# Turning a pair's sums with two transpositions, where two products with a merging matrix did it

### What is the reference?

```python
def gcn(h, W, b):
    m = (h @ W)[src] * norm[:, None]
    return jax.ops.segment_sum(m, dst, num_segments=N) + b
h_nuc = jax.nn.elu(gcn(X[:, :32], W_nuc, b_nuc))
h_surf = jax.nn.elu(gcn(X[:, 32:], W_surf, b_surf))
h_fused = jnp.concatenate([h_nuc, h_surf], axis=1)
return jax.nn.softmax(gcn(h_fused, W_fuse, b_fuse), axis=1)
...
message = node_features[source]
y = _mlp3(message, WM1, bM1, WM2, bM2, WM3, bM3)
z = jax.ops.segment_sum(y, destination, num_segments=node_features.shape[0])
return _mlp3(jnp.concatenate([node_features, z], axis=-1), WU1, bU1, WU2, bU2, WU3, bU3)
...
x = _layernorm(x + _L0_gnn_ref(x, edge_index, batch0, ...), axis=-1)
x = _layernorm(x + _L1_gnn_ref(x, edge_index, ...), axis=-1)
```

### What does the change do?

`sums_t` is transposed by two full 128 by 128 transpositions, so a PSUM row holds a node's 64 high and 64 low sums, 256 columns per pair in place of 128. VectorE then takes the high half and, behind a wait of its own, adds the low half. The power of two moves from the merging matrix to the scale of ScalarE's copy, read from a column of `scales`; `stack` and `merge` go.

```diff
-        stack = sb("stack", [P, F], F32)
-        scales = sb("scales", [P, 2], F32)
+        scales = sb("scales", [P, 3], F32)
...
+                chain.link(nc.vector.tensor_scalar(bits[:, 5:6], bits[:, 2:3], -14.0 * EXP1, None, ALU.add))
...
-                chain.link(nc.vector.tensor_copy(scales[:, :], self.ps_pow[:, 0:2]))
-                nc.vector.tensor_scalar(merge[:, :], stack[:, :], scales[:, 1:2], None, ALU.mult)
+                chain.link(nc.vector.tensor_copy(scales[:, :], self.ps_pow[:, 0:3]))
...
+        def halves(turned):
+
+            whole = turned[:, 0:2 * P].rearrange("p (a f) -> p a f", f=2 * F)
+            return whole[:, :, 0:F], whole[:, :, F:2 * F]
...
# Finish.shift (stage 2)
-                    nc.vector.tensor_tensor(part, Hf[:, own, :], sums.rearrange("p (a f) -> p a f", f=F),
-                                            ALU.add).then_inc(added, 1)
+                    high, low = halves(sums)
+                    chain.link(nc.vector.tensor_tensor(part, Hf[:, own, :], high, ALU.add))
+                    nc.vector.tensor_tensor(part, part, low, ALU.add).then_inc(added, 1)
...
-        def merge_parts(to, sums_t):
+        def turn_parts(to, sums_t):
 
             for c in range(2):
-                mm = nc.tensor.matmul(to[:, F * c:F * c + F], sums_t[:, P * c:P * c + P], merge[:, :], start=True,
-                                      stop=True)
+                mm = nc.tensor.transpose(to[:, P * c:P * c + P], sums_t[:, P * c:P * c + P], ident[:, :])
             return mm
...
# stage 1, VectorE
-                            add_pair(pair, ps_node[:, 0:2 * F], True).then_inc(added, 1)
+                            high, low = halves(ps_node)
+                            nc.vector.tensor_tensor(pair_rows(pair), pair_rows(pair), high, ALU.add) \
+                                .then_inc(half_added, 1)
+                            dve.wait_ge(half_added, e + 1)
+                            nc.vector.tensor_tensor(pair_rows(pair), pair_rows(pair), low, ALU.add).then_inc(added, 1)
...
# stage 1, ScalarE
-                            nc.scalar.activation(sums_t[:, e % 3, :], ps_out[:, 0:DP], ACT.Copy).then_inc(copied, 1)
+                            nc.scalar.activation(sums_t[:, e % 3, :], ps_out[:, 0:DP], ACT.Copy,
+                                                 scale=scales[:, 1:2]).then_inc(copied, 1)
...
# stage 3, VectorE
-                                add_pair(taken[e], sums, False).then_inc(added, 1)
+                                high, low = halves(sums)
+                                nc.vector.tensor_copy(pair_rows(taken[e]), high).then_inc(half_added, 1)
+                                dve.wait_ge(half_added, e + 1)
+                                nc.vector.tensor_tensor(pair_rows(taken[e]), pair_rows(taken[e]), low,
+                                                        ALU.add).then_inc(added, 1)
```

More of the change, by code:

```diff
@@ L209, in build @@
         iota_k = sb("iota_k", [P, P], F16)
-        stack = sb("stack", [P, F], F32)
-        scales = sb("scales", [P, 2], F32)
+        scales = sb("scales", [P, 3], F32)
         tops = sb("tops", [P, UNITS], F32)
         top = sb("top", [P, 1], F32)
-        bits = sb("bits", [1, 5], I32)
+        bits = sb("bits", [1, 6], I32)
         soft = sb("soft", [P, 3, 2, F], F32)
         soft_sums = sb("soft_sums", [P, 3, 4, 2], F32)
-        merge = sb("merge", [P, F], F32)
         flag = sb("flag", [1, 1], I32)
@@ L566, in _ @@
                         chain.link(nc.vector.tensor_scalar(ident[:, :], tri_i[:, 0:P], 0.0, None, ALU.is_equal))
-                        nc.vector.tensor_tensor(stack[:, :], ident[:, 0:F], ident[:, F:2 * F], ALU.add)
                         nc.vector.tensor_scalar(before[:, :], tri_i[:, 0:P], 0.0, None, ALU.is_lt)
@@ L756, in tensor @@
                 pe.wait_ge(self.powers, 1)
-                nc.tensor.matmul(self.ps_pow[:, 0:2], ones[0:1, :], bits[:, 3:5].bitcast(F32), start=True,
+                nc.tensor.matmul(self.ps_pow[:, 0:3], ones[0:1, :], bits[:, 3:6].bitcast(F32), start=True,
                                  stop=True).then_inc(self.sent, 1)
             def scalar(self, act):
-                act.wait_ge(self.step, 5)
+                act.wait_ge(self.step, 6)
                 for own in self.cuts:
@@ L809, in every_pair, with pair_rows, __init__ @@
                 body(NP // 3 * 3 + b, NP // 3, b)
[L811 to L817, removed]
-        class Finish:
[L822 to L826, removed]
+        def halves(turned):
+            whole = turned[:, 0:2 * P].rearrange("p (a f) -> p a f", f=2 * F)
+            return whole[:, :, 0:F], whole[:, :, F:2 * F]
+        def pair_rows(j):
+            return Hf[:, 2 * j:2 * j + 2, :]
+        class Finish:
+            B = 8
+            def __init__(self, turned):
+                self.A = 4 if turned else 3
+                tag = "_t" if turned else ""
+                self.shifted, self.exped = sem("shifted" + tag), sem("exped" + tag)
+                self.step_a, self.step_b = sem("step_a" + tag), sem("step_b" + tag)
             def exponent(self, act, t, b):
@@ L976, in first_sum @@
                 stored = [sem(f"counts_stored{b}") for b in range(3)]
-                summed, copied, merged, added = (
-                    sem("pair_" + n) for n in ("summed", "copied", "merged", "added"))
+                summed, copied, merged, half_added, added = (
+                    sem("pair_" + n) for n in ("summed", "copied", "merged", "half_added", "added"))
                 gather = Gather("_1", 0, ps_g)
@@ L1120, in copy_gathered @@
                                 nc.scalar.activation(sums_t[:, e % 3, :], gather.bank(b)[:, q % 2 * DP:q % 2 * DP + DP],
-                                                     ACT.Copy, scale=2.0 ** -UNIT).then_inc(copied, 1)
+                                                     ACT.Copy, scale=scales[:, 2:3]).then_inc(copied, 1)
                         def expand(j, what):
@@ L1183, in turn @@
                                 pe.wait_ge(added, e)
-                            merge_parts(ps_node, sums_t[:, e % 3, :]).then_inc(merged, 1)
+                            turn_parts(ps_node, sums_t[:, e % 3, :]).then_inc(merged, 1)
                         def free(b):
@@ L1236, in later_sum @@
                 loaded = [sem(f"counts_loaded{b}{tag}") for b in range(3)]
-                summed, copied, merged, added = (
-                    sem("pair_" + n + tag) for n in ("summed", "copied", "merged", "added"))
+                summed, copied, merged, half_added, added = (
+                    sem("pair_" + n + tag) for n in ("summed", "copied", "merged", "half_added", "added"))
                 parts = Parts(tag, ps_max, ps_pow, tables[nth])
@@ L1294, in turn @@
                                 pe.wait_ge(added, e - 1)
-                            merge_parts(ps_node[:, e % 2, :], sums_t[:, e % 3, :]).then_inc(merged, 1)
+                            turn_parts(ps_node[:, e % 2, :], sums_t[:, e % 3, :]).then_inc(merged, 1)
                         def free(b):
@@ L1327, in copy @@
                                 act.wait_ge(summed, t + 1)
-                                what, unit = ps_sum[:, t % 2, 0:DP], 1.0
+                                what, unit = ps_sum[:, t % 2, 0:DP], scales[:, 1:2]
                             else:
                                 act.wait_ge(gather.tiles_summed, gather.last_batch(q // 2) + 1)
-                                what, unit = gather.bank(q // 2)[:, q % 2 * DP:q % 2 * DP + DP], 2.0 ** -UNIT
+                                what, unit = gather.bank(q // 2)[:, q % 2 * DP:q % 2 * DP + DP], scales[:, 2:3]
                             if e >= 3:
@@ L1348, in take @@
                             dve.wait_ge(merged, e + 1)
-                            sums = ps_node[:, e % 2, 0:2 * F]
+                            sums = ps_node[:, e % 2, :]
                             if not finish:
@@ L1842, in build @@
         gcn_dense()
-        finish = Finish()
+        finish = Finish(True)
         with nc.If_ne(general, 0):
@@ L1846, in build @@
             general_sum("_g2", True)
-            finish.alone()
+            Finish(False).alone()
         with nc.Else():
```

### What did one profiled run look like?

How to read it: one execution, slowest core, us unless ns; L and a number is a source line. 1 busy time by engine, 2 the same in 40 slices (tenths; PEclk the granted TensorE clock), 3 DMA queues, 4 the chain that set the end, 5 groups by cost and what they waited for, 6 DMA issues and landing times. The chain is left out here.

```text
span 2090.9 us, 42386 instructions
## 1 busy us (share of the span) xinstructions
PE 1882.6 (90%) x17277; PEld 1657.6 (79%) x17277; DVE 1199.2 (57%) x2265; ACT 908.3 (43%) x1880; POOL 1154.9 (55%) x1115
## 2 busy tenths in 40 slices
PE   0139999999999999979999999995979999999996
PEld 0129999999999997767998898984769999999964
DVE  5779999999999994662435534445521111111158
ACT  6559999999999995640000000002210000000043
POOL 3256666666666660105777777760047777777510
PEclk9989999999999999989999999997989999999998
DMA  4335555555555553018877787850088787877402
GB/s 117 104 124 203 204 211 195 209 204 203 203 199 207 204 202 127 0 54 338 311 292 288 277 312 274 296 184 0 0 336 318 288 309 286 308 300 294 185 14 48
DMA packets 73836, 430.20 MB, mean 206 GB/s; under 512 B 33879, under 2 KB 38000, under 8 KB 58928
## 3 DMA queue, kind: packets, MB, share of 16 engines
q1 hardware_dynamic: 35600, 377.48, 46.0%
q0 software_dynamic: 35024, 40.44, 7.3%
q10 hardware_dynamic: 3024, 9.64, 1.1%
HBM read 289.40 MB, written 138.07 MB: 204 GB/s over the span
## 5 line engine op out<-in xcount | busy, mean ns | idle before, releaser
L903 POOL DMA_INDIRECT rows<-table_dram,row_idx x1032 | 1086.7, 1053 | 567.6 <-issue 296.2
L1309 PE MATMUL ps_sum<-region,HL 128*128 128x256 fp8e4 x7644 | 885.9, 275 | 10.1 <-DMA region<-counts_dram 5.1
L1309 PEld LDWEIGHTS ps_sum<-region,HL 128*128 128x128 f16 x7644 | 746.4, 99 | 96.6 <-DMA region<-counts_dram 5.3
L1175 PE MATMUL ps_out<-region,HL 128*128 128x256 fp8e4 x3822 | 623.1, 273 | 2.3 <-ACT sums_t L1112 1.8
L1158 ACT ACTIVATE region<-ps_cnt 128x392 uint16<-128x392 f32 x1248 | 608.2, 517 | 36.5 <-PE ps_cnt L1196 25.9
L1196 PE MATMUL ps_cnt<-hot_k,hot_l 128*128 128x196 bf16 x2496 | 562.5, 251 | 19.0 <-DVE hot_k L1056 16.4
L1175 PEld LDWEIGHTS ps_out<-region,HL 128*128 128x128 f16 x3822 | 355.4, 98 | 35.4 <-issue 6.7
L1334 ACT ACTIVATE sums_t<-ps_sum 128x256 f32<-128x256 f32 x78 | 29.9, 383 | 764.6 <-PE ps_sum L1309 720.4
L911 DVE TENSOR_TENSOR hot_g<-rel,iota_k 128x512 f16<-128x512 f16 x258 | 108.6, 423 | 328.3 <-PE ps_g L941 321.7
L1056 DVE TENSOR_TENSOR hot_k<-hot_b,weight 128x1600 bf16<-128x1600 bf16 x312 | 293.9, 982 | 0.0
L1196 PEld LDWEIGHTS ps_cnt<-hot_k,hot_l 128*128 128x128 bf16 x2496 | 247.4, 100 | 38.9 <-DVE hot_k L1056 14.2
(11 more groups left out here) (191 smaller groups left out, 1317.1 us busy)
## 6 DMA issues: line engine op xcount, KB each, us to landing
region<-counts_dram SPq DMA_DIRECT2D x76, 3136.0 KB
counts_dram<-region SPq DMA_DIRECT2D x39, 3136.0 KB, 10.1
rows<-table_dram,row_idx POOLq DMA_INDIRECT x1032
table_dram<-HL ACTq DMA_DIRECT2D x21, 448.0 KB, 7.5
out_dram<-X SPq DMA_DIRECT2D x13, 224.0 KB
region<-row_first_in SPq DMA_DIRECT2D x1, 832.0 KB, 4.7
region<-edge_rows_in,row_of POOLq DMA_INDIRECT x25, 3.7
region<-edge_rows_in SPq DMA_DIRECT2D x1, 345.0 KB
```

The lines of the kernel that those rows point to most:

```text
L903: nc.gpsimd.indirect_dma_start(out=rows[:, TB * k + i, :], out_offset=None, in_=self.table, in_offset=bass.IndirectOffsetOnAxis(ap=row_idx ...
L1175: mm = nc.tensor.matmul(ps_out[:, 0:DP], HL[:, h, :], counts8[buffer(j)][:, h, :], start=h == 0, stop=h == NB - 1, skip_group_check=True)
L1309: mm = nc.tensor.matmul(ps_sum[:, t % 2, 0:DP], HL[:, h, :], counts8[slot(t)][:, h, :], start=h == 0, stop=h == NB - 1)
```

### How fast was the old version?

| stretch, us | stage | TensorE | VectorE | ScalarE | GpSimd | mean TensorE clock |
|---|---|---|---|---|---|---|
| 120 to 400 | 1 | 260.08 | 270.53 | 260.08 | 175.00 | 0.98 |
| 400 to 770 | 1 | 369.03 | 359.15 | 351.97 | 243.15 | 1.00 |
| 1150 to 1350 | 2 | 196.31 | 88.78 | 13.21 | 147.41 | 0.98 |
| 1500 to 1900 | end of a dense layer, 3 | 388.09 | 58.76 | 23.27 | 271.19 | 0.98 |
| whole span | | 1882.6 | 1199.2 | 908.3 | 1154.9 | 0.973 |

### What did the forecast say?

TensorE was taken to bound stages 2 and 3 and to share stage 1 with VectorE. Stage 2's 12.7 us plus stage 3's 11 less stage 1's 2 gave about 22 us, 2067 us, range 2059 to 2079.

### Did it help?

New time over old: 0.9958, so close to no change.

The changed kernel took 2084.23 us (median of 20 runs, 2080.18 to 2087.41), the kernel before 2091.76 us in the runs taken with it. The ratio is 0.9958, 95% interval 0.995 to 0.9967: about 8.8 us gained by the ratio (the two medians lie 7.5 us apart). The change is faster, clear of the noise, but 22 us were forecast and the time lies above the stated range.

The account below looks back on a forecast made before the run.

Parts of the forecast that it names:

- The saving on a pair: All stages: two transpositions at 0.30 to 0.33 us replace merging products at 0.57 us, saving about 0.26 us of TensorE.
- ScalarE's scale in the copy costs nothing: ScalarE's copy: the added scale was counted as free, because the copies of gathered pairs have one already.
- 2 us of loss forecast: Stage 1: VectorE's additional adds outweigh what TensorE gives back, so the stage loses 2 us.
- VectorE as the engine that would take over: Stage 1, 400 to 770 us: second adds cost VectorE 9 us against 10.8 us idle, making it the limit.
- a us gained: Stage 1, 400 to 770 us: TensorE would give back 7 us, but VectorE limits the gain to a us or so.
- 4 us lost: Stage 1, 186 to 400 us: VectorE already sets the pace, so the additional adds cost about 4 us.
- 12.7 us forecast: Stage 2: TensorE's whole saving of 12.7 us was counted as gain.
- VectorE's slack: Stage 2: VectorE was taken to have slack, so the whole 12.7 us counted.
- 11 us forecast: Stage 3: of TensorE's 12.7 us saving, 11 us counted, as it catches up with the fetches near the end.
- The fetches: Stage 3: 344 fetches back to back at 1.25 us, 430 us, were taken as the next limit after TensorE.

### Why was the prediction wrong?

**The main cause.** The change saves TensorE 0.17 us a pair, 25 us over 147 pairs, and ends 8.8 us faster, where 22 us were forecast, because the engines that hand over around a pair's turn (the products that bring its sums to nodes by rows) took most of it back: TensorE waited 10.1 us more in stage 1, 4.0 in stage 2 and 2.7 in stage 3. Stage 1 lost most, as there the turn had covered ScalarE's copy of the one PSUM bank. There TensorE's wait for ScalarE's copy rose from 1.8 us (7 times) to 11.9 us (37 times), and the stage's sum products spanned 670.1 us against 669.6 us before. With six steps of TensorE free of sum products around the copy in place of two, and the copy issued earlier, the wait was 0.6 us and the stage 664.8 us. The prediction has no term for this wait.

**The saving on a pair was mis-sized: 0.26 us forecast, 0.17 us measured.** The prediction priced both forms by their busy time (0.57 and 0.30 to 0.33 us a pair). In these traces a matmul's record reaches into the next one's. From the start of the turn to the start of the next product it was 0.39 us before and 0.22 us after. The Trainium skill, *Perfetto Trace Analysis*, Identifying the Most-Contended Engine, says that matmul busy share is not a good measure of how close a kernel is to roofline, because pipelined instructions look smaller in the trace. Here, too, busy time misleads, but the records of a turn look larger: 0.56 us of record stand against 0.39 us of time. That alone takes 38 us of possible gain to 25, or 8.3 us for the 49 pairs of each stage.

**"ScalarE's scale in the copy costs nothing" was wrong.** The gathered pairs' copies had a scale before, but a constant; the change brings a column. The copy of 128 by 256 went from 0.39 to 0.48 us. In the kernel before with only the scale moved to the copy, the copy took 0.48 us and stage 1 grew by 3.8 us; in the changed kernel with the scale given to VectorE instead, the copy was back at 0.39 us, the wait for it fell from 11.9 to 8.5 us and stage 1 by 3.0 us. The Trainium skill, *ScalarE: Activation LUTs*, What ACT_TABLE_LOAD costs, gives about 93 ns for each pointer operand of one value per partition; the trace agrees with 0.09 us.

**Stage 1: 2 us of loss forecast, 0.5 to 0.8 us measured, for another reason.** The loss was near the forecast only by luck: the prediction named VectorE as the engine that would take over (and its own two terms, a us gained and 4 us lost, make 3 and not 2). VectorE does not: with the adds of the low half left out the stage took 670.6 us and the wait for the copy was still 11.9 us; with the wait gone as well, 664.8 us with the adds and 664.9 without. What takes over is the copy. Between the last product of one pair and the first of the next, TensorE has only a few of the products that build the count matrices, one turn and the products of gathered rows to issue; the turn got 0.17 us shorter and the copy 0.09 us longer, and 0.26 us in each of 38 hand-overs is 9.9 us, next to the 10.1 us by which the wait rose. With 8.3 us saved and 10.1 us more of waiting the stage should have grown by 1.8 us; it grew by 0.5 us from first to last product and 0.8 us from first to last copy (the clock was low for longer at the start of the stage before), and the rest wasn't traced. Emptying the wait gave back 5.3 us and not 8.3, so not all that the turn saves could be had in this stage.

**Stage 2: 12.7 us forecast, 4.6 us measured.** VectorE's slack was real on average, but not where a bank of gathered pairs ends: two or three pairs follow each other there, and each goes through VectorE's shift, ScalarE's exponential, ScalarE's copy and the turn. Each such stop of TensorE grew from 1.85 to 2.49 us. With the second add left out it was 2.16 us, so that add makes 0.33 us of it; in the kernel before with the column alone it was 1.94 us, so the longer copy makes 0.09 us. The 0.22 us left are near the 0.17 us by which the turn that covers the chain got shorter, which wasn't tested by itself. In all TensorE waited for the copies 16.1 us there against 12.1 us (total us, times, longest; before, then after):

```profile
PE ps_node L949 <- ACT sums_t L1334: 12.1, 6, 3.1
...
PE ps_node L949 <- ACT sums_t L1338: 16.1, 7, 3.8
```

8.3 less 4.0 is 4.3 us, near the 4.6 measured, but that closeness is weaker than it looks: in the kernel before with the column alone stage 2 took 3.3 us more than before, and its waits for the copies explain 0.4 us of that. TensorE's clock falls behind some of the stops and not behind others, at about 1.5 us each.

**Stage 3: 11 us forecast, 6.4 us measured.** The fetches were not the limit: TensorE waited 1.4 us for fetched rows (1.8 before), and GpSimd still 5.2 us for TensorE. The saving was 8.3 us, and 2.7 us went to waits of TensorE for VectorE's second operation on the turned pair; before, it did not wait for VectorE there:

```profile
PE ps_node L949 <- DVE Hf L1360: 2.7, 5, 0.6
```

That would leave 5.6 us; the 0.8 us more are within what this stage differs between executions.

What held: TensorE bounds stages 2 and 3, the transpositions are cheaper than the merging products, and the change is faster.

### What carries over to other kernels?

Price a matmul by the distance from its start to the start of what follows on TensorE, not by its duration or its group's busy time. Before counting work taken off a saturated engine as gain, ask what that work covered: here a 0.39 us turn hid a copy of the only bank that the next pair needs, and whoever shortens such a filler must also shorten the hand-over or widen the gap. A per-partition column in place of a constant scale lengthened the instruction, and that counted in full where TensorE stood waiting for it. Compare whole times at equal mean clock, and stages of single executions only for differences above 2 to 3 us, unless a wait counted there says the same.

### What was unexpected in the hardware?

- A column as scale cost ScalarE 0.09 us a copy (0.384 to 0.473 us and 0.393 to 0.481 us, medians), and VectorE's operations on 128 by 128 went from 0.287 to 0.351 us with a column and a multiplication added.
- A float32 transposition of 128 by 128 took 0.11 us to the start of what follows (half of 0.22 us), its weights 0.141 us to load by the record, where a record of the float32 product of 64 columns took 0.10 us (a quarter of 0.39 us) and 0.192 us: the moving side is twice as wide and the step nearly the same.
- VectorE was busy 644 of 667 us in stage 1 and still off the path: taking away 13 us of its work there changed nothing.
- Behind a stop of TensorE of 1.85 us the clock fell in one place and not in another of the same execution: 17 equal products took 3.60 us after the one and 2.02 us after the other.
